# State-space layer of a fused transformer kernel: states on partitions instead of channels

## The chip, the cores and the metric

The kernel runs on one core of a Trainium2 chip as one launch. The metric is the device time of a run in microseconds (us), the median of the runs shown. The engines are TensorE (PE, its weight loads PEld), VectorE (DVE), ScalarE (ACT), GpSimd (POOL) and SyncE (SP, which issues most DMAs). SBUF and PSUM have 128 partitions; PSUM has 8 banks of 512 fp32 values per partition.

## What is computed

Sixteen sequences of 113 tokens (36 image patches, 77 text vectors) of width 256 pass four layers, each with a residual: attention, a mixture of 8 experts, a state-space layer and a quantised gated network. The change is in the third:

```python
xr = layernorm(h) @ in_proj_w.T + in_proj_b
x_in, res = split(xr, 2, axis=-1)                       # 256 channels each
xc = silu(causal_conv(x_in, conv_w, 4 taps) + conv_b)
delta, Bp, Cp = split(xc @ x_proj_w.T + x_proj_b, [64, 80], axis=-1)   # 64 + 16 + 16
delta = softplus(delta @ dt_proj_w.T + dt_proj_b)       # 256 channels
dA  = exp(delta[..., None] * A)                         # A = -exp(A_log), 16 states
dBu = delta[..., None] * Bp[:, :, None, :] * xc[..., None]
ys  = scan over time: state = dA * state + dBu          # per channel and state
y   = (ys * Cp[:, :, None, :]).sum(-1) + xc * D_param
h   = h + (y * silu(res)) @ out_proj_w.T + out_proj_b + x @ skip_proj_w.T + skip_proj_b
```

All is fp32 here, and the scan starts from zero at each sequence.

## The kernel before

The kernel is written engine by engine: every engine has its program in the order of the source, and semaphores counted hold them together. No scheduler reorders anything. The state-space layer goes through 8 groups of 2 sequences, so a group has N = 226 columns, and the 256 channels are two tiles (KT = 2) of 128 partitions. Before a group's scans come its turn (transposes), the input products, the convolution (8 products with diagonal matrices), the rank, B and C and delta products; they are done one or two groups ahead, between the scans of earlier groups.

A partition holds a channel. A group has 8 chunks of two states. In each chunk TensorE spreads the B rows of the two states over all partitions (`spread`, line 1868, bf16 in three parts), ScalarE takes two exponentials of 448 values into PSUM (`decays`, line 834), VectorE multiplies delta*x by B (`drives`, line 1358) and runs two scans of 452 (`scans`, line 1368), GpSimd multiplies the states by C (line 532) and in five chunks adds the two states (line 536), and TensorE adds the result into bank 6 with an identity product (`reduce`, lines 1881 and 1886). C is written to HBM and read back for all partitions (lines 457 and 461, on SP's queue). GpSimd also makes delta and delta*x for the next group (lines 512 and 514) and parts of the bf16 splitting (lines 503 and 507).

When all sums of a group are in bank 6, VectorE's gate (line 1374) multiplies them by silu(res), TensorE projects out (line 1902) on top of the skip product (lines 1892 and 1895), and VectorE adds that to the residual and takes statistics (lines 1379 and 1382). In the program of the next group the gate stands after the drive of chunk 1, ahead of its scans. In the seventh group VectorE also does the layernorm of the first twelve sequences for the next layer (from line 914). In the last group ScalarE and TensorE already normalise and transpose them (lines 723, 1758 and 727), and VectorE takes their maxima (line 1216).

Two places of the code tell the order best. VectorE's step is

```python
for c in range(CHUNKS):
    drives(g, c, par)
    if before and c == AT_GATE:
        gate(g - 1, 1 - par)
    scans(g, c)
    if before and c == AT_RESID:
        add_resid(g - 1)
```

and TensorE puts the convolution of later groups in halves around the last sum (`convolve(g + 2, (0,))` in chunk 7, `convolve(g + 1, (1,))` in chunk 0).

Of the kernel before, what the change touches and what calls it, by code (L numbers as in the profile page):

```python
# [10 lines left out]
F32 = mybir.dt.float32  # L11
# [6 lines left out]
P = 128  # L18
# [23 lines left out]
GB = 2  # L42
GROUPS = B // GB
N = GB * S
CHUNKS = STATES // 2
# [6 lines left out]
AT_REST, AT_MID, AT_LOW = 3, 5, 6  # L52
PAIRED = (0, 1, 2, 3, 7)
AT_SILU, AT_RANK, AT_RANK_OUT, AT_DT, AT_SOFTPLUS, AT_STEPS = 1, 2, 3, 3, 4, 5

AT_GATE, AT_OUT, AT_RESID = 1, 1, 2

AT_NORMALISE, AT_TURN, AT_COPY, AT_IN, AT_PAD, AT_CONV = 0, 4, 5, 5, 6, 7
OPENING = 1
AT_SKIP = (3, 4)  # L60
# [10 lines left out]
AT_EARLY = 4  # L71
# [10 lines left out]
C_REP = C_UP + S  # L82
C_E8 = C_REP + 32
# [31 lines left out]
def build(nc, a, out):  # L115
    ctx = ExitStack()
    with ctx:
# [29 lines left out]
        def decay_ps(n):  # L147
            return ps[:, 4 + n, 0:KT * N].rearrange("p (q s) -> p q s", s=S)
# [112 lines left out]
        bc_w = pl.take((KT, 96))  # L261
        bc_b = pl.take((1,), 96)
        dt_w = pl.take((D,), RANK)
        dt_b = pl.take((KT,))
        a_neg = pl.take((STATES,))
# [3 lines left out]
        outskip_b = pl.take((D,), 2)  # L269

        c_rows = [nc.dram_tensor(f"c_rows{n}", (STATES, N), F32).ap() for n in range(2)]
# [3 lines left out]
        pick = pl.take((32 * P // 2,), 96).bitcast(BF16).rearrange("p (j m) -> p j m", j=32)  # L275
        pl = Place(arena)
        xn3 = [pl.take((D,), S) for _ in range(GB)]
        x3T = [pl.take((KT, N)) for _ in range(2)]
        xpad = pl.take((KT, GB, TAPS - 1 + S))
        silu_res = [pl.take((KT, N)) for _ in range(2)]  # L280
        xc = [pl.take((KT, N)) for _ in range(2)]
        rankT = pl.take((N,), RANK)
        bc = pl.take((N,), 96)
        bc_rest = pl.take((N,), 96)
        bc_hi = pl.take((N // 2,), 96).bitcast(BF16)
        bc3 = [pl.take((N // 2,), 96).bitcast(BF16) for _ in range(2)]
        sp_abs = pl.take((KT, N))
        sp_relu = pl.take((KT, N))
        delta = [pl.take((KT, N)) for _ in range(2)]
        dx = [pl.take((KT, N)) for _ in range(2)]  # L290
        drive = [pl.take((2, KT, N)) for _ in range(2)]
        state = [pl.take((2, KT, N)) for _ in range(2)]
        c_all = [pl.take((STATES, N)) for _ in range(2)]
        read = [pl.take((2, KT, N)) for _ in range(2)]
        yT = pl.take((KT, N))

# [9 lines left out]
        def xg(j):  # L306
# [4 lines left out]
            if j == IN_GUQ + IN_XN2:  # L311
# [55 lines left out]
        proj_ps, proj_ready, dt_ps, softplus_ready = sem("proj_ps"), sem("proj_ready"), sem("dt_ps"), sem("softplus_ready")  # L367
        sp_step, bc_rest_ready, bc_mid_ready, bc3_ready, delta_ready, dx_ready = (sem("sp_step"), sem("bc_rest_ready"), sem("bc_mid_ready"), sem("bc3_ready"), sem("delta_ready"),
                                                              sem("dx_ready"))
        b_ps, decay_ready, c_out, c_in = sem("b_ps"), sem("decay_ready"), sem("c_out"), [sem("c_in0"), sem("c_in1")]  # L370
        drive_ready, state_ready, read_ready, read_used = sem("drive_ready"), sem("state_ready"), sem("read_ready"), sem("read_used")
        yT_ready, ssm_ps, resid3_ready = sem("yT_ready"), sem("ssm_ps"), sem("resid3_ready")
        pair_ready, entry_ready, xn4_dve = sem("pair_ready"), sem("entry_ready"), sem("xn4_dve")
# [12 lines left out]
        xmax_ready, xround, xclip, hround, hclip = sem("xmax_ready"), sem("xround"), sem("xclip"), sem("hround"), sem("hclip")  # L386
        gathered, resid2_ready = [sem(f"gathered{n}") for n in range(B // 4)], sem("resid2_ready")

        block = ctx.enter_context(nc.Block())


        @block.sync
        def _(sp):
# [40 lines left out]
            for dst, name in ((in_w, "in_w"), (in_b, "in_b"), (conv_w, "conv_w"), (conv_b, "conv_b"), (rank_w, "rank_w"),  # L434
                              (rank_b, "rank_b"), (bc_w, "bc_w"), (bc_b, "bc_b"), (dt_w, "dt_w"), (dt_b, "dt_b"),
                              (d_par, "d_par"), (out_w, "out_w"), (skip_w, "skip_w"), (outskip_b, "outskip_b")):
                sp.dma_start(dst, a[name]).then_inc(ssm_in, 16)
            sp.dma_start(raw_d, a["f_down"]).then_inc(ffn_d_in, 16)
            sp.dma_start(a_neg, a["a_log"].broadcast_to([P, STATES])).then_inc(ssm_in, 16)
# [10 lines left out]
            for n in range(B // 4):  # L450
                theirs = answers_e[4 * n * S:4 * (n + 1) * S].rearrange("(b s) d -> s b d", s=S)
                for rows in (slice(0, SROWS), slice(SROWS, S)):
                    sp.dma_start(xn2[rows, 4 * n:4 * n + 4, :], theirs[rows]).then_inc(gathered[n], 16)
            for g in range(GROUPS):
                par = g % 2
                sp.wait_ge(proj_ready, 4 * g + 2)
                sp.dma_start(c_rows[par], bc[STATES:2 * STATES, :]).then_inc(c_out, 16)
                sp.wait_ge(c_out, 16 * (g + 1))
                if g >= 2:
                    sp.wait_ge(read_ready, CHUNKS * (g - 1) + 2)  # L460
                sp.dma_start(c_all[par], c_rows[par].unsqueeze(0).broadcast_to([P, STATES, N])).then_inc(c_in[par], 16)
# [36 lines left out]
        def pool_ssm(pool):  # L498
            low = slice(64, 96)

            def without_high(g):
                pool.wait_ge(proj_ready, 4 * g + 4)
                pool.tensor_tensor(bc_rest, bc, bc_hi, ALU.subtract).then_inc(bc_rest_ready, 1)

            def without_mid(g, par):
                pool.wait_ge(bc_mid_ready, g + 1)
                pool.tensor_tensor(bc3[par][low, :], bc_rest[low, :], bc3[par][low, :], ALU.subtract).then_inc(bc3_ready, 1)

            def steps(g, par):
                pool.wait_ge(softplus_ready, g + 1)  # L510
                pool.wait_ge(xc_ready, KT * g + KT)
                pool.tensor_tensor(delta[par], sp_relu, sp_abs, ALU.add).then_inc(delta_ready, 1)  # L512
                pool.wait_ge(delta_ready, g + 1)
                pool.tensor_tensor(dx[par], delta[par], xc[par], ALU.mult).then_inc(dx_ready, 1)

            def step(g, par, c_loads, more=True):
                for c in range(CHUNKS):
                    k = g * CHUNKS + c
                    kp = c % 2
                    if more and c == AT_REST:  # L520
                        without_high(g + 1)
                    if more and c == AT_STEPS:
                        steps(g + 1, 1 - par)
                    if more and c == AT_LOW:
                        pool.wait_ge(read_ready, k + 2)
                        without_mid(g + 1, 1 - par)
                        pool.wait_ge(bc3_ready, g + 2)
                    if c == 0:
                        pool.wait_ge(c_in[par], c_loads)
                    pool.wait_ge(state_ready, 2 * k + 4)  # L530
                    pool.wait_ge(read_used, k + 1)
                    pool.tensor_tensor(read[kp], state[kp], c_all[par][:, 2 * c:2 * c + 2, :].unsqueeze(2).broadcast_to([P, 2, KT, N]), ALU.mult)\  # L532
                        .then_inc(read_ready, 1)
# [9 lines left out]
            with pool.Fori(0, (GROUPS - 2) // 2) as i:  # L543
                for half in range(2):
                    step(2 * i + 1 + half, 1 - half, 16 * i + 16 + 16 * half)
# [1527 lines left out]
```

## Time and profile before

| | us |
|---|---|
| runs | 754.22, 754.25, 750.54 |
| median | 754.22 |
| span of the profiled execution | 750.8 |
| TensorE busy | 674.9 |
| VectorE busy | 485.6 |
| ScalarE busy | 370.3 |
| GpSimd busy | 295.6 |

The profile gives the span, from the first to the last instruction, not the time of that execution as the runs are timed. Shares over the whole span mix stages with different limits; the state-space layer is the stretch from about 426 to 680 us. The granted TensorE clock is a mean over a stretch: 1.00 is 2.4 GHz and 0.50 is 1.2 GHz.

### The profile page before, as it was taken

The numbers are of one execution on the slowest core, as the hardware profiler recorded it, in microseconds if no ns is written. First come the engines' busy times: TensorE is split into PE (matmuls) and PEld (weight loads), VectorE is DVE, ScalarE is ACT, GpSimd is POOL, SyncE is SP. The second block draws the span as 40 slices with busy tenths as digits, with TensorE's granted clock in tenths as the row PEclk, the third lists the DMA queues.
The fourth block names the chain that finished last, engine by engine and source line by source line (L and its number), as shares of the span: only waits on it lengthen the run. The fifth ranks groups of instructions, "written<-read, shape, count | busy, mean of one in ns | idle before, by whom it ended". The sixth has DMA issues, their size and how long they took to land. (4 is left out here: it accounts for less than half of the span.)

```text
span 750.8 us, 12482 instructions
## 1 busy us (share of the span) xinstructions
PE 674.9 (90%) x4217; PEld 490.8 (65%) x4217; DVE 485.6 (65%) x872; ACT 370.3 (49%) x839; POOL 295.6 (39%) x249
## 2 busy tenths in 40 slices
PE   7889999998999998999996789999999995988786
PEld 5578888886566697999994565566566562444344
DVE  0566666666552224444224859999999999975886
ACT  0366666665311112222212556866866855724764
POOL 0011111110015103211111058888888886850526
PEclk9999999999999998999997879999999998898989
DMA  9900000000316137568534112202202202000003
GB/s 258 341 7 2 0 0 0 0 0 14 114 42 218 35 87 277 167 225 286 218 134 115 45 62 99 89 12 101 99 0 99 100 2 99 1 0 1 0 1 99
DMA packets 21002, 64.76 MB, mean 86 GB/s; under 512 B 4287, under 2 KB 12643, under 8 KB 16995
## 3 DMA queue, kind: packets, MB, share of 16 engines
q1 hardware_dynamic: 18851, 58.48, 23.0%
q0 software_dynamic: 2112, 5.77, 2.6%
q8 instruction: 24, 0.39, 0.2%
q14 instruction: 15, 0.12, 0.0%
HBM read 57.53 MB, written 6.70 MB: 86 GB/s over the span
## 5 line engine op out<-in xcount | busy, mean ns | idle before, releaser
L532 POOL TENSOR_TENSOR arena<-arena 128x904 f32<-128x904 f32 x64 | 124.6, 1947 | 34.7 <-DVE arena L1368 28.7
L1368 DVE TENSOR_TENSOR_SCAN arena<-ps,arena 128x452 f32<-128x452 f32 x128 | 133.6, 1086 | 7.0 <-ACT ps L834 2.1
L834 ACT ACTIVATE ps<-arena,sh_w 128x448 f32<-128x448 f32 x128 | 78.9, 631 | 57.7 <-DVE arena L1368 57.3
L1695 PE MATMUL ps<-work,arena 128*128 128x128 f32 x704 | 85.5, 281 | 3.6 <-DMA arena<-in_ex_w 3.6
L1695 PEld LDWEIGHTS ps<-work,arena 128*128 128x128 f32 x704 | 83.7, 197 | 4.4 <-ACT work L681 3.9
L607 ACT ACTIVATE work<-ps,work 113x113 f32<-113x113 f32 x256 | 66.5, 386 | 30.6 <-DVE work L974 30.6
L1358 DVE TENSOR_TENSOR arena<-arena,ps 128x904 f32<-128x904 f32 x64 | 69.0, 1078 | 12.1 <-PE ps L1868 11.9
L578 POOL DMA_INDIRECT answers_e<-work,slot_token x22 | 21.5, 979 | 126.2 <-DVE work L1145 126.2
L471 POOL TENSOR_TENSOR xT<-work 128x452 f32<-128x452 f32 x16 | 15.1, 942 | 139.1 <-DVE work L963 139.1
L1886 PE MATMUL ps<-arena,const 128*128 128x452 f32 x96 | 45.0, 593 | 12.9 <-POOL arena L532 12.9
L1141 DVE TENSOR_TENSOR work<-ps,work 128x512 f32<-128x512 f32 x22 | 15.2, 692 | 54.2 <-PE ps L1695 46.8
L1642 PE MATMUL ps<-xT,sh_w 128*128 128x452 f32 x128 | 50.3, 545 | 0.0
L1881 PE MATMUL ps<-arena,const 128*128 128x452 f32 x80 | 38.9, 568 | 11.4 <-POOL arena L536 10.9
L536 POOL TENSOR_TENSOR arena<-arena 128x452 f32<-128x452 f32 x40 | 45.8, 1144 | 3.1
L974 DVE TENSOR_REDUCE work<-ps 113x4 f32<-113x452 f32 x64 | 35.8, 621 | 11.5 <-PE ps L1496 11.5
L1703 PE MATMUL ps<-arena,work 128*128 x176 | 41.7, 380 | 0.8 <-DVE work L1145 0.8
L1642 PEld LDWEIGHTS ps<-xT,sh_w 128*128 128x128 f32 x128 | 23.8, 190 | 21.7 <-issue 20.8
L668 ACT ACTIVATE work<-ps 128x452 f32<-128x452 f32 x16 | 8.6, 547 | 55.3 <-PE ps L1642 55.3
L685 ACT ACTIVATE work<-ps 128x512 f32<-128x512 f32 x22 | 13.1, 597 | 45.9 <-PE ps L1695 45.9
L1502 PE MATMUL ps<-const,work 113*113 113x113 f32 x256 | 33.6, 264 | 1.7 <-ACT work L607 1.7
L1886 PEld LDWEIGHTS ps<-arena,const 128*128 128x128 f32 x96 | 17.3, 201 | 27.3 <-POOL arena L532 17.2
L1475 PE MATMUL ps<-work 128*128 128x113 f32 x256 | 32.6, 281 | 2.3 <-ACT work L601 1.7
(271 smaller groups left out, 1349.9 us busy)
## 6 DMA issues: line engine op xcount, KB each, us to landing
arena<-in_ex_w SPq DMA_DIRECT2D x22, 1024.0 KB, 5.4
arena<-c_rows SPq DMA_DIRECT2D x8, 1808.0 KB, 6.5
arena<-in_ex_w SPq DMA_DIRECT2D x8, 512.0 KB, 7.1
rows_in<-xn SPq DMA_DIRECT2D x4, 448.0 KB
xn<-answers_e SPq DMA_DIRECT2D x4, 448.0 KB
out<-resid SPq DMA_DIRECT2D x8, 224.0 KB
arena<-in_patches SPq DMA_DIRECT2D x3, 576.0 KB, 5.9
sh_w<-in_sh_w SPq DMA_DIRECT2D x1, 1536.0 KB, 12.5
```

The lines of the kernel that those rows point to most:

```text
L532: pool.tensor_tensor(read[kp], state[kp], c_all[par][:, 2 * c:2 * c + 2, :].unsqueeze(2).broadcast_to([P, 2, KT, N]), ALU.mult)\
L536: pool.tensor_tensor(read[kp][:, 0], read[kp][:, 0], read[kp][:, 1], ALU.add).then_inc(pair_ready, 1)
L607: last = act.activation(probs[:, r, j], ps[0:S, 3 + r, j * S:(j + 1) * S], ACT.Exp, bias=negmax[:, h:h + 1])
L834: act.activation(decay_ps(n)[:, :, 1:], delta[par].rearrange("p k (b s) -> p (k b) s", b=GB)[:, :, 1:], ACT.Exp, scale=a_neg[:, 2 * c + n: ...
L974: dve.tensor_reduce(negmax[:, 4 * r:4 * r + 4].unsqueeze(2), ps[0:S, 3 + r, 0:4 * S].rearrange("p (j s) -> p j s", j=4), AX.X, ALU.max, ne ...
L1358: dve.tensor_tensor(drive[kp], dx[par].unsqueeze(1).broadcast_to([P, 2, KT, N]), ps[:, 2 + kp, 0:2 * N].rearrange("p (n s) -> p n s", n=2) ...
L1368: dve.tensor_tensor_scan(state[kp][:, n].rearrange("p k s -> p (k s)"), decay_ps(n).rearrange("p q s -> p (q s)"), drive[kp][:, n].rearran ...
L1642: last = pe.matmul(ps[:, bank, 0:4 * S], sh_w[:, at + k * HID + m * P:at + k * HID + (m + 1) * P], xT2[:, k, bass.ds(g * 4 * S, 4 * S)], s ...
L1695: last = pe.matmul(ps[:, bank, m * ETILE:(m + 1) * ETILE], held, xgT[par][:, k, :], start=k == 0, stop=k == KT - 1, skip_group_check=True)
L1703: last = pe.matmul(ps[:, 6, 0:D], e_hT[par][:, m, :], down_w[:, bass.ds(e * HT * D + m * D, D)], start=m == 0, stop=m == HT - 1)
L1881: pe.matmul(ps[:, 6, 0:KT * N], ident, read[kp][:, 0].rearrange("p k s -> p (k s)"), start=False, stop=c == CHUNKS - 1, skip_group_check=T ...
L1886: last = pe.matmul(ps[:, 6, 0:KT * N], ident, read[kp][:, n].rearrange("p k s -> p (k s)"), start=False, stop=False, skip_group_check=True)
```

## The change

A partition now holds one of the 16 states and one of 8 channels; 32 such rounds cover the 256 channels. A group has 8 units; a unit is 4 rounds of 226 columns, so 904 values on each partition, and two units are a piece. For this, delta and delta*x of a group (128 partitions x 452) are written to HBM in four DMAs each (line 474 of the changed program), and read back in four pieces each (lines 485 and 493, taking turns), in which 16 partitions hold the same channel's rows. B and C come from products with repeated weights, so each partition has its own state's row; B is copied into PSUM bank 7 for VectorE's drives. An exponential covers 896 values, a scan 904. Three of the eight drives (units 3, 5 and 7) are GpSimd's. A readout multiplies the state by C in place. The sum over the 16 states is a product with 0 and 1 weights of 32 columns: four products per piece, one on each group of 32 output partitions. The bf16 splitting, the spread products, the pair sums and C's way through HBM go. All loops over groups are unrolled, x3T and silu(res) are held three times, six states and four drives are kept.

The pieces of the diff below are, in this order, the buffers, SP's program, and a group's step of GpSimd, ScalarE, VectorE and TensorE.

```diff
-        c_rows = [nc.dram_tensor(f"c_rows{n}", (STATES, N), F32).ap() for n in range(2)]
+        delta_rows = [nc.dram_tensor(f"delta_rows{n}", (P, KT * N), F32).ap() for n in range(2)]
+        dx_rows = [nc.dram_tensor(f"dx_rows{n}", (P, KT * N), F32).ap() for n in range(2)]
...
+            def wide_rows(rows, piece):
+                return rows.rearrange("(s c r) f -> s c (r f)", s=PIECES, r=4)[piece].unsqueeze(0).broadcast_to([STATES, PER, 4 * KT * N])
+
             for g in range(GROUPS):
                 par = g % 2
-                sp.wait_ge(proj_ready, 4 * g + 2)
-                sp.dma_start(c_rows[par], bc[STATES:2 * STATES, :]).then_inc(c_out, 16)
...
+                    sp.wait_ge(ready, g + 1)
+                    for r in range(4):
+                        sp.dma_start(rows[par].rearrange("(q r) f -> r q f", r=4)[r],
+                                     source[32 * r:32 * r + 32].rearrange("p k s -> p (k s)")).then_inc(written, 16)
+                for piece in range(PIECES):
...
+                    if before[0] >= 0:
+                        wait_landed(sp, delta_in, *before)
+                    if piece == 0:
+                        sp.wait_ge(delta_out, 64 * (g + 1))
+                    sp.dma_start(delta_wide[piece].rearrange("p k f -> p (k f)"), wide_rows(delta_rows[par], piece)).then_inc(delta_in[piece % 2], 16)
...
+                    sp.dma_start(dx_wide[piece].rearrange("p k f -> p (k f)"), wide_rows(dx_rows[par], piece)).then_inc(dx_in[piece % 2], 16)
...
+            def step(g):
+                drives(g, 3)
+                reads(g, 0)
+                reads(g, 1)
+                drives(g, 5)
+                reads(g, 2)
+                if g + 1 < GROUPS:
+                    steps(g + 1)
+                reads(g, 3)
+                drives(g, 7)
+                for c in range(4, UNITS):
+                    reads(g, c)
...
+            def step(g):
+                more, turn_next = g + 1 < GROUPS, g + 2 < GROUPS
+                for c in range(UNITS):
+                    if c == 6 and more:
+                        b_to_ps(g + 1)
+                    if c < UNITS - 1:
+                        decays(g, c + 1)
+                    elif more:
+                        decays(g + 1, 0)
                     if more:
+                        if c == 0:
+                            silus(g + 1)
+                        if c == 1:
+                            rank(g + 1)
+                        if c == 3:
                             softplus(g + 1)
+                            spread(g + 1)
...
+                for c in range(UNITS):
+                    if c + 1 < UNITS and c + 1 not in POOL_DRIVES:
+                        drives(g, c + 1)
+                    if g > 0 and c == AT_GATE:
+                        gate(g - 1)
                     scans(g, c)
+                    if g > 0 and c == AT_RESID:
+                        add_resid(g - 1)
...
+                if more:
+                    drives(g + 1, 0)
...
+            def reduce(g, piece):
+
+                k = g * UNITS + 2 * piece
+                pe.wait_ge(read_ready, k + 2)
+                for r in range(4):
+                    rows = slice(32 * r, 32 * r + 32)
+                    last = pe.matmul(ps[rows, 6, 0:KT * N], sum_up[:, piece, :], state[(k + r // 2) % STATES_HELD][:, r % 2, :], start=False,
+                                     stop=piece == PIECES - 1, tile_position=(0, 32 * r), skip_group_check=True)
+                last.then_inc(read_used, 1)
...
+            def step(g):
+                more, turn_next = g + 1 < GROUPS, g + 2 < GROUPS
+                if g > 0:
+                    skip(g - 1)
+                    reduce(g - 1, PIECES - 1)
+                if more:
+                    project_rank(g + 1)
+                if g > 0:
+                    project_out(g - 1)
+                if more:
+                    project_dt(g + 1)
+                open_sum(g)
+                reduce(g, 0)
+                if more:
+                    project_bc(g + 1)
+                if turn_next:
+                    turn(g + 2)
...
+                reduce(g, 1)
+                if turn_next:
+                    for half in range(2):
+                        project_in(g + 2, half)
...
+                reduce(g, 2)
+                if turn_next:
+                    convolve(g + 2)
```

Two places of the order follow. On TensorE, before, around the end of a group: the spread products are L1868, the sums L1886 (two states) and L1881 (one), the convolution L1840, the output product L1902.

```order
L1886 MATMUL ps<-arena,const 128x452 x2
L1840 MATMUL ps<-arena,xT 128x226 x4
L1868 MATMUL ps<-arena,xT 128x226 x2
L1881 MATMUL ps<-arena,const 128x452
L1840 MATMUL ps<-arena,xT 128x226 x4
L1868 MATMUL ps<-arena,xT 128x226 x2
L1902 MATMUL ps<-sh_w,arena 113x256 x4
```

The same place in the changed program: sums are L1917, the convolution L1875, the skip product L1924 and L1928, the rank product L1882, the output product L1935.

```order
L1917 MATMUL ps<-arena,xT 32x452 x4
L1875 MATMUL ps<-arena,xT 128x226 x8
L1924 MATMUL ps<-arena,ones 113x512
L1928 MATMUL ps<-sh_w,arena 113x256 x4
L1917 MATMUL ps<-arena,xT 32x452 x4
L1882 MATMUL ps<-arena,sh_w 64x226 x2
L1935 MATMUL ps<-sh_w,arena 113x256 x4
```

The whole convolution and the whole skip product now stand between the third and the fourth sum of a group; before, half a convolution stood on each side of the last sum, and the skip product in the middle of the group.

On GpSimd, before, in the first group: readouts are L532, pair sums L536, the splitting L503 and L507, delta and delta*x L512 and L514.

```order
L503 TENSOR_TENSOR arena<-arena 96x226
L532 TENSOR_TENSOR arena<-arena 128x904
L536 TENSOR_TENSOR arena<-arena 128x452
L532 TENSOR_TENSOR arena<-arena 128x904
L512 TENSOR_TENSOR arena<-arena 128x452
L514 TENSOR_TENSOR arena<-arena 128x452
L532 TENSOR_TENSOR arena<-arena 128x904
L507 TENSOR_TENSOR arena<-arena 32x226
```

The changed program there, one group: drives are L546, readouts L554, delta and delta*x L534 and L538.

```order
L546 TENSOR_TENSOR arena<-arena 128x904
L554 TENSOR_TENSOR arena<-arena 128x904 x2
L546 TENSOR_TENSOR arena<-arena 128x904
L554 TENSOR_TENSOR arena<-arena 128x904
L534 TENSOR_TENSOR arena<-arena 128x452
L538 TENSOR_TENSOR arena<-arena 128x452
L554 TENSOR_TENSOR arena<-arena 128x904
L546 TENSOR_TENSOR arena<-arena 128x904
L554 TENSOR_TENSOR arena<-arena 128x904 x4
```

A group now opens with the drive of unit 3, ahead of the readouts of units 0 and 1, and delta and delta*x of the next group stand after the readout of unit 2.

## Rows read from the trace of the kernel before

**Rows 1.** Page, part 5: line, engine, shapes, count | busy, mean ns | idle before.
```profile
L532 POOL TENSOR_TENSOR arena<-arena 128x904 f32<-128x904 f32 x64 | 124.6, 1947 | 34.7 <-DVE arena L1368 28.7
L1368 DVE TENSOR_TENSOR_SCAN arena<-ps,arena 128x452 f32<-128x452 f32 x128 | 133.6, 1086 | 7.0 <-ACT ps L834 2.1
```
**Rows 2.** Stretch: length, busy by engine (x instructions), granted clock, DMA share, GB/s.
```profile
core 0: us, PE busy (x) PEld busy (x) DVE busy (x) ACT busy (x) POOL busy (x), PEclk, DMA share, GB/s
540.00:560.00 20.00, 18.68 (x85) 13.37 (x82) 18.68 (x20) 12.93 (x23) 17.86 (x13) 1.00 0.18 72
```
**Rows 3.** Timeline of VectorE: start us, us, engine line, xcount [idle before].
```profile
470.36 0.62 DVE L1374 TENSOR_TENSOR arena<-ps,arena 128x452 f32<-128x452 f32 x1
...
624.65 0.90 DVE L914 TENSOR_TENSOR lnt<-stats 113x12 f32<-113x12 f32 x1
...
631.29 1.09 DVE L1358 TENSOR_TENSOR arena<-arena,ps 128x904 f32<-128x904 f32 x1
...
645.09 0.63 DVE L1374 TENSOR_TENSOR arena<-ps,arena 128x452 f32<-128x452 f32 x1 [0.27 <-PE ps L1881]
...
648.74 2.09 DVE L1368 TENSOR_TENSOR_SCAN arena<-ps,arena 128x452 f32<-128x452 f32 x2
650.74 0.67 DVE L1379 TENSOR_TENSOR resid<-ps,resid 113x512 f32<-113x512 f32 x1
...
652.11 1.08 DVE L1358 TENSOR_TENSOR arena<-arena,ps 128x904 f32<-128x904 f32 x1
...
675.78 0.63 DVE L1374 TENSOR_TENSOR arena<-ps,arena 128x452 f32<-128x452 f32 x1 [3.36 <-PE ps L1881]
```
**Rows 4.** Timeline of GpSimd.
```profile
625.47 1.98 POOL L532 TENSOR_TENSOR arena<-arena 128x904 f32<-128x904 f32 x1
627.41 1.14 POOL L512 TENSOR_TENSOR arena<-arena 128x452 f32<-128x452 f32 x1
628.63 1.13 POOL L514 TENSOR_TENSOR arena<-arena 128x452 f32<-128x452 f32 x1
```
**Rows 5.** Timeline of TensorE; an fp32 product is two records.
```profile
197.02 1.73 PE L1593 MATMUL ps<-xT,router_w 128*32 128x452 f32 x16
...
419.19 3.22 PE L1840 MATMUL ps<-arena,xT 128*128 128x226 f32 x16
...
440.81 5.01 PE L1840 MATMUL ps<-arena,xT 128*128 128x226 f32 x16 [1.84 <-ACT arena L781]
...
481.40 1.11 PE L1892 MATMUL ps<-sh_w,ones 2*113 2x512 f32 x2
...
483.59 1.03 PE L1895 MATMUL ps<-sh_w,arena 128*113 128x256 f32 x4
```
**Rows 6.** Timeline of ScalarE: the softplus of a group and a pair of exponentials.
```profile
481.81 0.76 ACT L820 ACTIVATE arena<-ps,sh_w 128x226 f32<-128x226 f32 x2
...
483.87 0.59 ACT L825 ACTIVATE arena<-arena 128x452 f32<-128x452 f32 x1
484.36 1.18 ACT L834 ACTIVATE ps<-arena,sh_w 128x448 f32<-128x448 f32 x2
```
**Rows 7.** Stretches of 2 us in the first broadcast of C; columns as in rows 2.
```profile
430.00:432.00 2.00, 0.00 (x0) 0.00 (x0) 1.26 (x2) 1.91 (x5) 0.53 (x1) 0.50 0.97 398
432.00:434.00 2.00, 1.54 (x7) 1.35 (x8) 0.95 (x1) 1.18 (x2) 0.40 (x1) 0.50 0.96 412
```
**Rows 8.** Line 446, loads of 128 KB: from issue to landing.
```profile
DMA to landing us min/median/max: 2.0/2.1/3.4
```
**Rows 9.** Timeline of ScalarE: the rank part of the first group.
```profile
426.33 0.43 ACT L806 ACTIVATE arena<-ps,sh_w 64x226 f32<-64x226 f32 x1
```
**Rows 10.** Stretches of 2 us around 444; columns as in rows 2.
```profile
442.00:444.00 2.00, 2.00 (x7) 1.80 (x6) 0.49 (x1) 0.00 (x0) 0.80 (x1) 0.50 0.00 0
444.00:446.00 2.00, 2.00 (x10) 1.90 (x9) 0.00 (x0) 0.11 (x1) 0.00 (x0) 0.81 0.00 0
```
**Rows 11.** Timeline of TensorE and ScalarE: a transposed block and its eviction.
```profile
661.37 0.94 PE L1758 MATMUL ps<-const,xn 113*128 113x113 f32 x8
...
662.34 0.93 ACT L727 ACTIVATE work<-ps 128x904 f32<-128x904 f32 x1 [0.79 <-PE ps L1758]
```

More of the change, by code:

```diff
@@ L516, in step @@
[L516 to L533, printed above, removed]
-                    if c in PAIRED:
-                        pool.wait_ge(read_ready, k + 3)
-                        pool.tensor_tensor(read[kp][:, 0], read[kp][:, 0], read[kp][:, 1], ALU.add).then_inc(pair_ready, 1)
@@ L538, in pool_ssm, with drives @@
[L538 to L546 removed]
+                pool.tensor_tensor(dx, delta, xc[g % 2], ALU.mult).then_inc(dx_ready, 1)
+            def drives(g, c):
+                k = g * UNITS + c
+                pool.wait_ge(bc_ready, g + 1)
+                wait_landed(pool, dx_in, g, c // 2)
+                if k >= DRIVES:
+                    pool.wait_ge(state_ready, k - DRIVES + 1)
+                pool.tensor_tensor(drive[k % DRIVES].rearrange("p k (m s) -> p (k m) s", m=KT),
+                                   unit_of(dx_wide, c).rearrange("p (q s) -> p q s", s=N),
+                                   bc[g % 2][:, 0, :].unsqueeze(1).broadcast_to([P, 2 * KT, N]), ALU.mult).then_inc(drive_pool, 1)
@@ L548, in _ @@
+            for g in range(GROUPS):
+                step(g)
         @block.gpsimd
@@ L1382, in add_resid @@
                     dve.bn_stats(stats[:, GB * g + q, :], resid[:, GB * g + q, :]).then_inc(stats_done, 1)
-            def step(g, par, more=True, before=True, turn_next=True):
-                for c in range(CHUNKS):
-                    drives(g, c, par)
-                    if before and c == AT_GATE:
-                        gate(g - 1, 1 - par)
+            def step(g):
[5 more added lines that the diff above has]
+                        gate(g - 1)
                     scans(g, c)
-                    if before and c == AT_RESID:
+                    if g > 0 and c == AT_RESID:
                         add_resid(g - 1)
@@ L1408, in dve_ssm @@
             dve.wait_ge(wqT_ready, 2 + 2 * FT + FT // 2)
-            for n in range(2):
-                dve.memset(decay_ps(n)[:, :, 0:1], 0.0).then_inc(entry_ready, 1)
+            for pair in range(2):
+                dve.memset(decay_ps(pair).rearrange("p (q s) -> p q s", s=S)[:, :, 0:1], 0.0).then_inc(entry_ready, 1)
             dve.wait_ge(entry_ready, 3)
             opening_steps()
-            step(0, 0, before=False)
-            with dve.Fori(0, (GROUPS - 4) // 2) as i:
-                for half in range(2):
-                    step(2 * i + 1 + half, 1 - half)
-            step(GROUPS - 3, 1)
-            step(GROUPS - 2, 0, turn_next=False)
-            step(GROUPS - 1, 1, more=False, turn_next=False)
-            gate(GROUPS - 1, 1)
+            drives(0, 0)
+            for g in range(GROUPS):
+                step(g)
+            gate(GROUPS - 1)
             add_resid(GROUPS - 1)
@@ L1821, in turn, with project_in @@
                 last.then_inc(x3T_ps, 1)
-            def project_in(g, par, half, first=False):
+            def project_in(g, half):
                 pe.wait_ge(x3T_ready, g + 1)
-                if not first:
+                if g > 0 and half == 0:
                     pe.wait_ge(softplus_ready, g)
@@ L1964, in pe_ssm @@
             turn(1)
-            spread(0, 0, 0)
-            step(0, 0, before=False)
-            with pe.Fori(0, (GROUPS - 4) // 2) as i:
-                for half in range(2):
-                    step(2 * i + 1 + half, 1 - half)
-            step(GROUPS - 3, 1)
-            step(GROUPS - 2, 0, turn_next=False)
-            step(GROUPS - 1, 1, more=False, turn_next=False)
-            reduce(GROUPS - 1, CHUNKS - 1, 1)
-            warm(pe, 0, WARM_GATE)
+            for half in range(2):
+                project_in(1, half)
@@ L1975, in pe_ssm @@
+            convolve(1)
+            for g in range(GROUPS):
+                step(g)
+            pe.wait_ge(x4T_ready, FG - 1)
+            skip(GROUPS - 1)
+            reduce(GROUPS - 1, PIECES - 1)
+            warm(pe, 2, WARM_GATE)
             project_out(GROUPS - 1)
-            warm(pe, 0, WARM_NORM)
+            warm(pe, 2, WARM_NORM)
         @block.tensor
```

515 lines of the change are left out of this document (237 added, 278 removed).

## Prediction

> **What bounds the kernel now.** I read the costliest groups first, then stretches of 20 us, then the timelines of VectorE, GpSimd, TensorE and ScalarE between the opening of the state-space layer (426 us) and its last gate (676 us). The scans have waited 7.0 us in all against 133.6 us of work, while GpSimd's readouts have waited 34.7 us, most of it for scans [rows 1]. In a steady stretch VectorE is busy 18.68 of 20 us, TensorE 18.68, GpSimd 17.86, and the clock is granted in full [rows 2]. So VectorE bounds the layer. The gates (state sum times silu, one per group) mark its pace: the first starts at 470.36, the seventh at 645.09, the eighth at 675.78 [rows 3]. The 174.73 between the first and the seventh are six groups and one early layernorm (624.65 to 631.29, 6.6) [rows 3]: 28.0 us a group.
>
> **What the change does to each engine.** I write d, s and r for the drive, scan and readout of a unit; a group has units 0 to 7, and a unit holds as many elements per partition as a chunk did (904). VectorE keeps five drives of 1.1 and has eight scans in place of eight pairs of 2.0 (start to start), a gate of 0.6, residual and statistics 1.4 [rows 3]: 23.5 a group against 27 now. A scan of 904 in one instruction is not in the trace; its two halves are the upper end, and the pair's own overlap leaves little under 1.9, so I take 2.0. GpSimd loses the pair sums and the splitting of B and C and gains three drives: 11 x 1.94, plus 2.35 for delta and delta*x [rows 4], is 23.7. Both have room under 28.0. The exponentials are the same elements: one of 896 costs between 0.63 (its half) and 1.18 (the pair) [rows 6]; I take 1.05.
>
> The state sum of two units is now four fp32 products with 32 columns each, on four column tiles. The router does eight of that form over 452 columns in 1.73 [rows 5] (an fp32 product is two records), so four cost 0.9. One after another they would cost 0.8 each, twice a product over 226, of which eight take 3.22 [rows 5]. TensorE then works some 20 us of a group: input, convolution and skip 3.2 each, the sums 3.6, the rest (ten products over 226 columns at 0.4, the output, the turn) an estimate of 6.6.
>
> New are the DMAs: per group eight small writes, then eight loads of 926 KB. The row broadcast of now has their form; it moves 398 and 412 GB/s in two stretches with the DMA engines 97 and 96% busy [rows 7], so a load takes L = 2.3 when they queue, and the first of them 1.8 more (a load of 128 KB lands after 2.1 [rows 8], of which 0.3 is data). Eight loads are 18.4 us of a group: no bound by themselves. [...]
>
> **The loops that set the new pace.** The loads make one. After r1 GpSimd runs d5 and r2 (three units with r1, 5.85), then delta (1.2); the write takes 3.0 with its issues; then come 1.8 and four loads until the second piece of delta*x lands. On that stands GpSimd's d3, ahead of r0 and r1 of the next group (3.9). Sum 15.8 + 4L = 25.0.
>
> TensorE's order makes a longer one. The convolution for two groups ahead stands behind the third sum, which needs r5; behind the convolution stands the whole skip product of this group; behind that the fourth sum, on which the gate waits; behind the gate on VectorE s1, and behind s1 GpSimd's train. Step by step: third sum 0.9 and a hop of 0.15; convolution 3.2; skip 3.2 (481.40 to 484.62); fourth sum 0.9 and a hop of 0.2 [rows 5]; gate and s1 2.6 [rows 3] and a hop of 0.1; then r1, d5, r2, delta, delta*x, r3, d7, r4, r5, which is 7 x 1.94 + 2.35 = 15.9 [rows 4]. Sum 27.2. ScalarE just fits: after s2 the exponential of 1.05 and the softplus of 2.64 (481.81 to 484.45) [rows 6] end about when r2 does.
>
> The clock adds to it. With the change TensorE has hardly more than the turn to do between the B and C products and the second sum, some 5 us. The trace shows what such a gap costs: after a pause of 1.84 [rows 5] the granted clock is 0.50 (1.2 of 2.4 GHz) and is back some 4 us into steady work (0.81 in the mean of 444 to 446) [rows 10]. The input products fall into that part. At half clock (3.2 for four) they push the padding, the last exponential, s7 and the drives behind it, until the gate comes 0 to 1.4 later. I take 0.6: **27.8 a group**, against 28.0.
>
> **The opening.** The rank part leaves ScalarE at 426.8 [rows 9], as now; the delta product takes until 427.9, and only then B and C run, at half clock (3.2), to 431.2; two evictions 0.9, softplus 2.64 [rows 6]: 434.7. VectorE has delta at 435.4 and delta*x at 436.0. Write 3.0: 438.4. The first delta piece lands at 442.5, the pieces of delta*x at 444.8, 449.4, 454.0, 458.6. GpSimd runs d3 from 449.4 and r0, so r1 starts at 453.3. Its train of 15.9 and TensorE's 8.55 later the first gate starts at 477.8, **7.4 later** than now. The second group's input and convolution products, which now interrupt group 0, are hidden in the wait for the loads.
>
> **The end.** Five groups of 27.8 put the sixth gate at 616.8. In the seventh group nothing is convolved, and VectorE is the bound: gate and s1 2.6, s2 2, residual 1.4, d4 1.1, s3 and s4 4, d6 1.1, s5 2, early layernorm 6.6, s6 and s7 4, then d0, d1, s0, d2 of the last group 5.3: seventh gate at 646.9. In the last group GpSimd starts r1 at 649.6, waits for s3 at 656.0 and ends r5 at 663.8. ScalarE's last exponential stands behind the eviction of the third transposed block, which needs the third sum: 1.1, transposes 0.94, eviction 0.93 [rows 11], exponential 1.05 and hops make 668.0; s7 670.0, r7 672.0, sum 1.1: last gate at 673.1. Now it is 675.78: **2.7 us earlier**. What follows it is untouched.
>
> The profiled execution's span is 750.8; its own time is not among the runs, whose median, 754.2, is 3.4 above it. From either the sum is -2.7: **751.5 us** as a median, 0.4% under. About 0.5% (750.4 to 758.0) is what a measurement of this kernel can tell from no change.
>
> **Rivals.**
> (a) *A shorter loop.* TensorE's ends are modelled and its runs overlap, so the 8.55 of its part may be too long, and the clock may hold: 25.5 to 27.0 a group, five times 0.8 to 2.3 less, 740 to 747.5. For it: GpSimd's and VectorE's sums of 23.7 and 23.5. Against: TensorE's order is fixed.
> (b) *The loads become the bound (slower).* The place is the second piece of delta*x on SP's queue, with d3 on GpSimd behind it. It decides from 15.8 + 4L = 27.8, that is L = 3.0 (308 GB/s). At 272 GB/s, L = 3.4: 29.4 a group (+8) and the opening 4.4 later: 764. For it: each load reads the same 58 KB sixteen times over, with writes between. Against: [rows 7].
> (c) *The clock stays at half through convolution and skip (slower).* +3 a group: 766.5. For it: each group now has a thin stretch. Against: from the second sum on TensorE has work for over 10 us.
> (d) *The 32-column products don't run four at a time, or pay for the change of form (slower).* In turn, two sums of the loop cost 2.3 more each: 32.4 a group, 774.5. If each of four changes of form on the loop cost half a sum, 0.45 (an estimate), it is 1.8 a group: 760.5. [...] Against both: the router's 1.73 [rows 5].
>
> **Chances and range.** Forecast case (27.0 to 28.6 a group, 747.5 to 755.5) 0.42; (a) 0.18; (b) 0.15; (c) 0.15; (d) 0.06, half of it the change of form; still faster than (a) 0.04. The range from 738 to 768 leaves out most of (d), the far ends of (b) and (c), and the last. Of the forecast case 0.16 lies over 0.5% faster and 0.26 within 0.5%: faster 0.38, same 0.26, slower 0.36. Cases of both signs hold most of it; the forecast's own range is 747.5 to 755.5.
>
> **What would show it.** The gates: 478, then each 27.8 later, the last at 673. Each waits for TensorE, which runs from the third sum through convolution and skip to the fourth without a pause. Loads of 2.3 each and a GpSimd that waits before r1 and not before d3 confirm the loop; sums of 0.9 confirm the column tiles. If VectorE is busy over 90% of a steady stretch, the loop was wrong and (a) holds. If the first gate is right and the pace wrong, what d3 and the convolution wait for tells (b) from (c). If GpSimd's instructions take longer than 1.94 beside the loads, all is longer.

## The result, and the profile after

The changed kernel takes **830.9 us** (median of 4 runs, 828.8 to 833.4) against 752.9 for the kernel before, a ratio of 1.105 (1.101 to 1.110). Forecast were 751.5 and a range that ended at 768: the time is outside it, on the slow side. The profiled execution has a span of 827.0. Against the sum of the forecast (748.1 as a span) the gates put the 78.9 us in these places:

```profile
496.26 0.62 DVE L1410 TENSOR_TENSOR arena<-ps,arena 128x452 f32<-128x452 f32 x1
...
681.44 0.62 DVE L1410 TENSOR_TENSOR arena<-ps,arena 128x452 f32<-128x452 f32 x1
...
718.72 0.62 DVE L1410 TENSOR_TENSOR arena<-ps,arena 128x452 f32<-128x452 f32 x1
...
751.16 0.63 DVE L1410 TENSOR_TENSOR arena<-ps,arena 128x452 f32<-128x452 f32 x1 [3.01 <-PE ps L1917]
```

These are the first, sixth, seventh and eighth gate on VectorE's timeline [rows 3]. The first comes at 496.3, not 477.8: 18.5. The next five groups take 185.2, which is 37.0 each, not 27.8: 46.2. From the sixth to the seventh it is 37.3, not 30.1, and on to the eighth 32.4, not 26.2: 13.4. After the last gate stand 75.8 us as against 75.0: 0.8.

The page of the changed kernel, the chain of waits and four of the costliest groups (columns as in [rows 1]):

```profile
DMA arena<-dx_rows 27%; PE ps L1731 9%; PE ps L1678 6%; PE ps L1739 4%; PE ps L1511 4%; ACT work L631 4%; PE ps L1697 3%; PE ps L1538 2%; DMA dx_rows<-arena 2%; SPq L474 2%; PE ps L1529 2%; PE ps L1482 2%; POOL resid L528 2%; PE ps L1517 2%; PE ps L1822 2%
...
L1404 DVE TENSOR_TENSOR_SCAN arena<-ps,arena 128x904 f32<-128x904 f32 x64 | 127.8, 2026 | 14.8 <-ACT ps L866 14.8
L554 POOL TENSOR_TENSOR arena<-arena 128x904 f32<-128x904 f32 x64 | 123.5, 1947 | 14.0 <-DVE arena L1404 14.0
L1391 DVE TENSOR_TENSOR arena<-arena,ps 128x904 f32<-128x904 f32 x40 | 43.1, 1095 | 109.0 <-DMA arena<-dx_rows 109.0
L546 POOL TENSOR_TENSOR arena<-arena 128x904 f32<-128x904 f32 x24 | 46.9, 1956 | 147.9 <-issue 92.9
```

The instructions cost what the forecast gave them: a scan of 904 2.03 us (2.0), GpSimd's units 1.95 (1.94), drives 1.10 (1.1). What is new is the waiting: VectorE's drives stood 109 us for the loads of delta*x. For GpSimd's drives the page names "issue" for the most part, but the same loads end the wait, as the next rows show. They are SP's queue, then GpSimd and VectorE, from one group's write to the next:

```profile
583.39 1.70 SPq L474 DMA_DIRECT2D delta_rows<-arena  x4
...
587.06 0.52 SPq L485 DMA_DIRECT2D work<-delta_rows  x1
...
593.55 0.52 SPq L485 DMA_DIRECT2D work<-delta_rows  x1
597.79 0.53 SPq L493 DMA_DIRECT2D arena<-dx_rows  x1
602.85 0.52 SPq L485 DMA_DIRECT2D xT<-delta_rows  x1
606.94 0.51 SPq L493 DMA_DIRECT2D arena<-dx_rows  x1
...
620.16 1.72 SPq L474 DMA_DIRECT2D delta_rows<-arena  x4
```
```profile
582.16 1.14 POOL L534 TENSOR_TENSOR arena<-arena 128x452 f32<-128x452 f32 x1
...
606.99 1.95 POOL L546 TENSOR_TENSOR arena<-arena 128x904 f32<-128x904 f32 x1 [10.04 <-issue]
608.91 3.82 POOL L554 TENSOR_TENSOR arena<-arena 128x904 f32<-128x904 f32 x2
615.11 1.96 POOL L546 TENSOR_TENSOR arena<-arena 128x904 f32<-128x904 f32 x1 [2.38 <-issue]
...
618.93 1.15 POOL L534 TENSOR_TENSOR arena<-arena 128x452 f32<-128x452 f32 x1
```
```profile
606.89 1.10 DVE L1391 TENSOR_TENSOR arena<-arena,ps 128x904 f32<-128x904 f32 x1 [5.08 <-DMA arena<-dx_rows]
```

A load is issued as soon as the one two pieces earlier has landed, so the issues at 593.55, 597.79, 602.85 and 606.94 tell when the first four loads of this group landed. At 606.9, with the fourth, both engines start to multiply. This is the loop of the loads that the prediction wrote as 15.8 + 4L, and the last wait is one that it did not have: delta to its end 1.2, writes up to the first load 3.7 (not 3.0), four loads 19.9 (not 11.0), d3 and r0 3.8, then r1, d5, r2 with a wait of 2.4 for the third piece 8.1. Together, from 582.16 to 618.93, it is 36.8. The wait for TensorE is gone from the gates in the steady groups; every engine has holes (columns as in [rows 2]):

```profile
540.00:560.00 20.00, 14.50 (x69) 9.72 (x68) 11.45 (x7) 8.57 (x15) 17.01 (x10) 0.86 0.93 207
...
592.00:600.00 8.00, 6.24 (x32) 4.01 (x31) 4.28 (x4) 6.70 (x9) 3.92 (x3) 1.00 1.02 223
```

VectorE is busy 11.45 of 20 us, before 18.68 [rows 2]. The second row is the answer to [rows 7]: the DMA engines are busy all the time (1.02), but move **223 GB/s**, where the broadcast of C moved 398 and 412. They are not idle between packets; each packet takes longer: with 7232 bytes a packet, 16 engines and a share of 1.02, 223 GB/s make it 0.53 us (an estimate from this row). At 223 GB/s the eight loads of a group take 33 of its 37 us, so what the forecast held to be "no bound by themselves" at 18.4 nearly is one.

### The profile page after: what moved, and what is told of

Its sections match the earlier page's. It is cut to its first block, busy times and chain, and to the rows that moved or that the text cites. A ratio compares the mean times of both kernels' runs of the same rounds, so it can differ in the third digit from the quotient of the medians.

```text
span 827.0 us, 12033 instructions
## 1 busy us (share of the span) xinstructions
PE 671.4 (81%) x4171; PEld 478.3 (58%) x4171; DVE 452.9 (55%) x788; ACT 350.2 (42%) x759; POOL 282.4 (34%) x217
## 3 DMA queue, kind: packets, MB, share of 16 engines
q1 hardware_dynamic: 29907, 106.65, 50.5%
## 4 chain that ended last, share of the span: by engine, by line
PE 41%; DMA 31%; DVE 8%; issue 6%; ACT 5%; POOL 4%; SPq 4%; POOLq 0%; DVEq 0%; ACTq 0%
DMA arena<-dx_rows 27%; PE ps L1731 9%; PE ps L1678 6%; PE ps L1739 4%; PE ps L1511 4%; ACT work L631 4%; PE ps L1697 3%; PE ps L1538 2%; DMA dx_rows<-arena 2%; SPq L474 2%; PE ps L1529 2%; PE ps L1482 2%; POOL resid L528 2%; PE ps L1517 2%; PE ps L1822 2%
## 5 line engine op out<-in xcount | busy, mean ns | idle before, releaser
L1404 DVE TENSOR_TENSOR_SCAN arena<-ps,arena 128x904 f32<-128x904 f32 x64 | 127.8, 2026 | 14.8 <-ACT ps L866 14.8
L554 POOL TENSOR_TENSOR arena<-arena 128x904 f32<-128x904 f32 x64 | 123.5, 1947 | 14.0 <-DVE arena L1404 14.0
L1391 DVE TENSOR_TENSOR arena<-arena,ps 128x904 f32<-128x904 f32 x40 | 43.1, 1095 | 109.0 <-DMA arena<-dx_rows 109.0
L546 POOL TENSOR_TENSOR arena<-arena 128x904 f32<-128x904 f32 x24 | 46.9, 1956 | 147.9 <-issue 92.9
L866 ACT ACTIVATE ps<-work,sh_w 128x896 f32<-128x896 f32 x48 | 48.2, 1010 | 86.3 <-DVE arena L1404 63.6
L1917 PE MATMUL ps<-arena,xT 128*32 128x452 f32 x256 | 43.9, 768 | 46.1 <-POOL arena L554 46.1
L503 POOL TENSOR_TENSOR xT<-work 128x452 f32<-128x452 f32 x16 | 15.1, 943 | 138.4 <-DVE work L995 138.4
L1935 PE MATMUL ps<-sh_w,arena 128*113 128x256 f32 x64 | 26.1, 578 | 30.4 <-DVE arena L1410 30.4
L1917 PEld LDWEIGHTS ps<-arena,xT 128*32 128x32 f32 x256 | 5.8, 125 | 60.2 <-POOL arena L554 53.6
L1866 PE MATMUL ps<-arena,sh_w 128*128 128x226 f32 x128 | 37.3, 462 | 2.7 <-ACT arena L796 2.7
L1866 PEld LDWEIGHTS ps<-arena,sh_w 128*128 128x128 f32 x128 | 32.1, 257 | 12.1 <-issue 6.5
L1935 PEld LDWEIGHTS ps<-sh_w,arena 128*113 128x113 f32 x64 | 16.3, 268 | 39.0 <-DVE arena L1410 34.7
```

The costliest lines, as they stand in the source:

```text
L546: pool.tensor_tensor(drive[k % DRIVES].rearrange("p k (m s) -> p (k m) s", m=KT), unit_of(dx_wide, c).rearrange("p (q s) -> p q s", s=N), ...
L554: pool.tensor_tensor(h, h, bc[g % 2][:, 1, :].unsqueeze(1).broadcast_to([P, 2 * KT, N]), ALU.mult).then_inc(read_ready, 1)
L866: act.activation(decay_ps(k % 2).rearrange("p (q s) -> p q s", s=S)[:, :, 1:], unit_of(delta_wide, c).rearrange("p (q s) -> p q s", s=S)[: ...
L1391: dve.tensor_tensor(drive[k % DRIVES].rearrange("p k (m s) -> p (k m) s", m=KT), unit_of(dx_wide, c).rearrange("p (q s) -> p q s", s=N), p ...
L1404: dve.tensor_tensor_scan(state[k % STATES_HELD].rearrange("p k f -> p (k f)"), decay_ps(k % 2), drive[k % DRIVES].rearrange("p k f -> p (k ...
L1866: last = pe.matmul(ps[:, 1 - m // KT, m % KT * N:(m % KT + 1) * N], in_w[:, k, m * P:(m + 1) * P], x3T[g % X3T_HELD][:, k, :], start=k == ...
```

## Why the loads run at half the rate

Four theories could explain it. P (places): the rate hangs on which partitions the sixteen DMA engines fill at the same time. Which engine carried a packet is not in the trace, so a run can only tell against P or leave it standing. A: rows that don't start at a multiple of 256 bytes. H: all engines reading the same few rows of HBM. S: shorter packets, or several loads in flight. The last three are tested by the first four runs; a time without a range beside it is that of one run.

**A plain row.** One row to 128 partitions, where the changed kernel repeats eight rows sixteen times.

```diff
-return rows.rearrange("(s c r) f -> s c (r f)", s=PIECES, r=4)[piece].unsqueeze(0).broadcast_to([STATES, PER, 4 * KT * N])
+return rows.rearrange("(s c r) f -> s c (r f)", s=PIECES, r=4)[piece][1:2].broadcast_to([P, 4 * KT * N])
```

> Every load fills the same 128 partitions with packets of the same 7232 bytes, but from one row (the second channel of the piece) broadcast to all partitions, in place of eight rows repeated sixteen times; so the partitions of the other seven channels get a wrong delta and delta*x. The work of all engines is the same. [...] Theory A (rows that don't start at a multiple of 256 bytes are read at half the rate: this row starts at 7232 plus a multiple of 57856): no change, 831. Theory H (the same few rows are read by all engines at once, now only one): no change or longer, 831 or more. Theory S (packets of 7232 bytes instead of 14464, or several loads in flight): no change, 831.

764.6 us (761.4 to 768.7), 1.018 (1.010 to 1.025) times the kernel before. A 4-us stretch of its trace:

```profile
593.00:597.00 4.00, 2.24 (x8) 1.14 (x8) 3.71 (x3) 3.96 (x7) 1.70 (x2) 1.00 1.03 432
```

Packets of the same size, number (29,907 on queue q1 in both runs) and destination now move 432 GB/s, which is 0.28 us a packet by the same estimate. A, H and S had no gain for this run; only P is left. The time is 8 us above the 740 to 757 that the author's other expectations give to loads of 2.2, which is taken up under the second bound.

**Other rows to the same places.** Each repetition reads one row further on, so a load reads 23 rows in place of 8. The partitions filled are the same; most of them get delta and delta*x of another channel.

```diff
+row = 4 * KT * N
+return bass.AP(rows.tensor, piece % 2 * PER * row, [[row, STATES], [row, PER], [1, row]])
```

> [...] Theory P (places in SBUF): no change, 4.1 to 4.5 us a load, a group of 37, 825 to 837. Theory H (a few rows read by all at once): 2.2 us a load and 740 to 757. Theory A (alignment) and theory S (packet size, loads in flight): no change, 831.

830.6 us, and

```profile
604.00:608.00 4.00, 0.20 (x2) 0.00 (x0) 0.00 (x0) 2.36 (x4) 0.00 (x0) 1.00 1.02 222
```

The time lies in P's 825 to 837. H falls: 23 rows are no faster than the same eight (222 and 223 GB/s), and the one row of the run before was read at 432.

**Aligned rows.** The buffers in HBM become 32 rows of 1920, and the write and the load take their 1808.

> The rows in HBM lie 7680 bytes apart in place of 7232, so that each starts at a multiple of 512 bytes; all else and all results are as in the changed kernel. Theory A (alignment of the rows): packets at twice the rate, 2.2 us a load, 740 to 757. Theories P, H and S: no change, 825 to 837.

831.2 us, and the loads move 218 GB/s:

```profile
592.00:600.00 8.00, 6.24 (x35) 4.78 (x34) 2.36 (x3) 6.21 (x10) 5.18 (x3) 0.99 1.02 218
```

A falls.

**Four rows, thirty-two times.**

```diff
-return ...[piece].unsqueeze(0).broadcast_to([STATES, PER, 4 * KT * N])
+return ...[piece][0:4].unsqueeze(0).broadcast_to([P // 4, 4, 4 * KT * N])
```

> Each load reads the first four rows of the piece, each group of four repeated 32 times, in place of eight rows sixteen times; the partitions of channels 4 to 7 get the delta and delta*x of channels 0 to 3. [...] Theories A and S: 831; theory H: 831 or a little less than that.

766.6 us, above the 740 to 757 for fast loads as with the plain row:

```profile
593.00:597.00 4.00, 2.89 (x9) 1.79 (x10) 2.89 (x2) 3.96 (x7) 1.83 (x1) 0.91 1.02 429
```

So it is not the repeating as such: 32 repetitions of four rows move 429 GB/s, 16 of eight rows 223. What differs is the shape of the pattern. P is still standing, but that the shape acts through the places filled together, and why some of them should be slow, is not shown by these runs.

**Other places.** By P the rate can change again when a load fills the partitions in another order. Here a partition holds channel p div 16, and a load is eight transfers to 16 neighbours:

```diff
+for c in range(PER):
+    parts = slice(STATES * c, STATES * (c + 1))
+    sp.dma_start(delta_wide[piece][parts]..., wide_rows(delta_rows[par], piece, c)).then_inc(...)
```

> A partition holds channel p div 16 and state p mod 16, and each load is eight transfers of 16 partitions, one row to 16 neighbours, one packet an engine; every result is as in the changed kernel. [...] Theory O (an engine is fast only into the partitions that a plain row deals it, and has half the rate into all others, whoever else writes): packets of 0.54, 4.1 to 4.5 a load, 825 to 850, the issues of 0.42 each hidden.

1000.4 us:

```profile
640.00:650.00 10.00, 0.52 (x3) 0.11 (x1) 1.02 (x1) 2.36 (x4) 0.00 (x0) 0.78 1.05 138
```

138 GB/s with busy engines (share 1.05), so not a fixed half for every other place (theory O, 825 to 850) but a third of 432. The control has the same eight transfers, to partitions 8 apart (`slice(c, P, PER)`), with state and channel placed as in the changed kernel:

> [...] If it is the small transfers that cost in the run before, this one is as long as that.

891.7 us, and this run has another bound: SP takes 0.62 us for each of these issues (4.95 for the eight of a load, one load behind the other), and the DMA engines are busy only 0.69 of the time.

```profile
590.00:600.00 10.00, 4.49 (x20) 2.32 (x20) 4.17 (x4) 2.44 (x4) 3.06 (x2) 0.84 0.69 185
```

If the rate holds with full queues, its 185 at 0.69 would be 268, an estimate: small transfers are not what brings the run before to 138, and the places are: by this estimate one row to 16 partitions 8 apart has nearly twice the rate of one row to 16 neighbours.

**Does it matter what is filled when?** The next runs leave nothing out of the computation. Partitions 0 to 63 hold channels 0 to 3, the others 4 to 7, and a load is two transfers of 64 partitions:

```diff
+for half in range(2):
+    parts = slice(P // 2 * half, P // 2 * (half + 1))
+    sp.dma_start(delta_wide[piece][parts]..., wide_rows(delta_rows[par], piece, half)).then_inc(...)
```

> State and channel of a partition are dealt out anew: partitions 0 to 63 hold channels 0 to 3, partitions 64 to 127 channels 4 to 7, and within a half four neighbours hold four channels of one state. Each load is two transfers of 64 partitions (four rows, sixteen times over); every result is as in the changed kernel. [...]

824.2 us, loads at 233 GB/s, where the changed kernel has 223. P stands with that, and so does a theory R: what is slow is not where the engines write but that partitions are filled by a pattern that repeats sixteen times. Against R speaks the pair of runs above: in both, one row is repeated over 16 partitions, and where these lie decides between 138 and some 268. Then a transfer of eight rows, meant to put half of the engines behind the others, goes ahead of each group's loads. It moves 231 KB from HBM to HBM, whose data nobody uses; that it puts engines behind is not in the trace.

```diff
+skew_from = bass.AP(rows_in.tensor, 0, [[7680, 8], [1, 4 * 4 * KT * N]])
+sp.dma_start(skew_to, skew_from).then_inc(rows_out, 16)
```

> [...] Theory R: the loads stay at 4.1 to 4.5, the extra transfer costs some 1 us a group on top, 835 to 845.

817.7 us (814.8 to 822.9): 1.090 (1.083 to 1.097). That is under R's 835 to 845, and far from the 764.6 of the plain row. The gain is small (6.5 us on the one run before), and it isn't the same in every group (columns as above):

```profile
490.00:500.00 10.00, 5.30 (x24) 3.08 (x23) 6.21 (x6) 2.77 (x6) 3.68 (x2) 0.76 1.03 234
...
642.00:652.00 10.00, 6.99 (x21) 4.21 (x18) 7.10 (x8) 4.51 (x7) 5.81 (x4) 0.67 1.03 273
...
712.00:722.00 10.00, 5.48 (x20) 3.57 (x20) 7.63 (x9) 6.50 (x11) 6.37 (x4) 0.58 1.03 286
```

A transfer of 32 packets of 7232 bytes in its place, into unused places of partitions 64 to 95, did no better:

```diff
-sp.dma_start(skew_to, skew_from).then_inc(rows_out, 16)
+sp.dma_start(skew_to, wide_rows(delta_rows[par], 0, 1)[0:8]).then_inc(rows_out, 16)
```

> [...] Theory O: no change from the run with halves alone, 507 ns, 820 to 830.

825.4 us. With the late skip product (below) it is 823.0 (821.4 to 827.5), 1.099 (1.094 to 1.104):

> The same, and TensorE runs the skip product behind the fourth state sum and the rank product. Theory P: 752 to 790, at the lower end level with the kernel before, as the run with a plain row and the late skip (752.8) is the floor of this. Theory O: 812 to 825.

Both times lie in O's ranges, and the second is above P's 752 to 790. But in one group of the last run, and in that one alone, the loads got to 340 GB/s:

```profile
526.00:536.00 10.00, 10.00 (x36) 5.66 (x34) 8.35 (x9) 4.94 (x9) 6.99 (x4) 0.73 1.02 340
...
560.00:570.00 10.00, 5.46 (x15) 3.54 (x14) 5.96 (x6) 3.38 (x6) 5.52 (x3) 0.72 1.02 228
```

The same places, filled by the same transfers, took data at 228 and at 340 GB/s, which a fixed rate for a place (theory O) does not allow. So the places of a load don't decide alone, which speaks for P, by which the order in time matters too; but a transfer ahead of each group did not bring the fast rate about in the others. Whether it puts engines out of step at all is not in the trace. P is what these runs leave standing, and no more.

## The second bound: TensorE's order

With fast loads (plain row) a group takes 29.6 us (481.1 to 629.3 for five), still 1.8 over the forecast. TensorE, ScalarE and VectorE there, from the third sum to the gate:

```profile
558.62 0.97 PE L1917 MATMUL ps<-arena,xT 128*32 128x452 f32 x8
559.51 3.32 PE L1875 MATMUL ps<-arena,xT 128*128 128x226 f32 x16
564.60 1.11 PE L1924 MATMUL ps<-arena,ones 2*113 2x512 f32 x2 [1.76 <-ACT arena L816]
565.64 2.97 PE L1928 MATMUL ps<-sh_w,arena 128*113 128x256 f32 x8
568.54 1.61 PE L1917 MATMUL ps<-arena,xT 128*32 128x452 f32 x8
```
```profile
562.46 1.28 ACT L816 ACT_TABLE_LOAD   x1
563.76 0.79 ACT L816 ACTIVATE arena<-ps,sh_w 128x226 f32<-128x226 f32 x2
```
```profile
570.23 0.63 DVE L1410 TENSOR_TENSOR arena<-ps,arena 128x452 f32<-128x452 f32 x1 [2.52 <-PE ps L1917]
```
```profile
566.00:568.00 2.00, 2.00 (x8) 1.44 (x6) 1.22 (x2) 1.54 (x2) 1.29 (x1) 0.62 0.97 409
568.00:570.00 2.00, 2.00 (x10) 0.20 (x8) 0.00 (x0) 0.00 (x0) 2.00 (x2) 0.53 1.06 445
```

The skip product shares bank 0 with the gate values of the group two ahead, and waits until ScalarE has read them out (`res_ready`). ScalarE gets to that after an exponential and a table load of 1.28: TensorE pauses 1.76, the granted clock is 0.62 and 0.53 behind the pause (1.00 is full speed), and the skip product and the fourth sum take 1.0 and 0.6 longer than at full clock (1.99 in the run below, 0.97 in the first row).

The convolution has ended by then, so the forecast's path over the third sum and the convolution isn't the one that sets the pace. Followed back from the gate of the next group, the chain of waits goes over the second sum, the input products, the padding, the exponential of unit 7 and s7 to ScalarE, which then has the exponential of unit 1, the table load and the silu ahead of the skip product (start us, us, engine, line):

```profile
582.84 1.74 PE ps L1917 x8
584.57 2.94 PE ps L1866 x8
...
588.57 0.94 ACT ps L866
...
589.63 2.05 DVE arena L1404
...
592.79 1.28 ACT L816
594.09 0.80 ACT arena L816 x2
...
594.93 1.11 PE ps L1924 x2
```

To test whether the place of the skip product is the bound, it goes behind the fourth sum and the rank product:

```diff
 if g > 0:
-    skip(g - 1)
     reduce(g - 1, PIECES - 1)
 if more:
     project_rank(g + 1)
 if g > 0:
+    skip(g - 1)
     project_out(g - 1)
```

> The loads with a plain row (of which the partitions of seven channels get a wrong delta and delta*x, as before) and the skip product behind the fourth sum. Theory T: loop of TensorE 24, loop of the loads 15.8 + 4 x 2.2 = 24.6, VectorE's own work 23.5: a group of 24.6 to 26 and 735 to 748. If the loop of TensorE was not the bound: 757 to 768.

752.8 us; the gates stand at 479.1 and 614.6, which is 27.1 a group. Theory T (TensorE's order is the bound once the loads are fast) is right in that the skip product ahead of the fourth sum held the pace, by 2.5 us a group. The chain above is not the loop over the third sum and the convolution that it names. The time is 5 above its range, because the loop of the loads, which takes over, is 27.5 (write to write) and not 24.6. SP, TensorE's skip product, GpSimd's d3, and two stretches:

```profile
542.10 1.72 SPq L474 DMA_DIRECT2D delta_rows<-arena  x4
...
545.79 0.36 SPq L485 DMA_DIRECT2D work<-delta_rows  x1
...
569.60 1.71 SPq L474 DMA_DIRECT2D delta_rows<-arena  x4
```
```profile
559.27 1.99 PE L1928 MATMUL ps<-sh_w,arena 128*113 128x256 f32 x8
```
```profile
558.84 1.95 POOL L546 TENSOR_TENSOR arena<-arena 128x904 f32<-128x904 f32 x1 [3.43 <-issue]
```
```profile
547.00:551.00 4.00, 3.89 (x20) 3.40 (x24) 1.21 (x1) 1.76 (x4) 4.00 (x3) 0.87 0.72 273
551.00:555.00 4.00, 4.00 (x24) 2.93 (x16) 2.99 (x2) 2.65 (x4) 3.23 (x2) 1.00 1.01 422
```

From the first issue to the fourth landing pass 13.0 us, 1.8 + 4 x 2.3 = 11.0 was the term: the queue runs full (422) only from the second load on. On slow loads the same move has nothing to win:

> As the run before, and TensorE runs the skip product of a group behind its fourth state sum and the next group's rank product, in place of ahead of the sum. In the run with a plain row a group took 30.0 us, gate to gate, and the chain went from the gate over two scans, GpSimd's train, the third sum and the convolution to the skip product, which waited 1.8 us for ScalarE's last silu and took 4.1. Theory T (that loop of TensorE's is the bound once the loads are fast): without skip and its wait the loop is some 24, the loads' loop of 26.1 is next, and the time is 738 to 752, below the kernel before. If GpSimd, VectorE or ScalarE was the true bound at 30.0, no more than 1 us a group is won: 757 to 775.

817.3 us (813.9 to 818.9) against 817.7: nothing. The expected 26.1 for the loads' loop is 15.8 + 4 x 2.3 + 1.1, with 1.1 for the extra transfer. Theory T's times had taken the loads for fast, which they weren't, and so they missed; that nothing is won fits it: the place of the skip product isn't the bound while the loads are.

## Why the prediction was wrong

- **Failed: the load, "L = 2.3 when they queue", and with it the place of the bound.** The price came from a plain row broadcast [rows 7], said to have the loads' form. It had not: 128 repetitions of one row there, 16 repetitions of eight rows here. L measured 4.1 to 5.1 between landings, and the first load took 6.5 (forecast 4.1). Rival (b) named the place (the second piece of delta*x, d3 behind it), the loop and the point from which it decides (L = 3.0); the loop comes to the measured 36.8 with the measured terms and the wait for the third piece. But its price stopped at L = 3.4 without a row behind it, and so the range ended 63 us short; its ground (the same 58 KB read sixteen times, writes between) was not the cause: other rows left the rate at 222, and the plain row had 432 with the same writes between. With a row of another form as its only source, L should have had a far end of its own, and the range with it.
- **Right: the costs of the instructions,** as above. The exponential took 1.01 (1.05). A sum of two units takes 0.97 at full clock (0.9), with 32 columns on four tiles at once: rival (d) falls.
- **Wrong path: TensorE's loop, 27.2 + 0.6.** With fast loads a group takes 29.6, and the chain runs over the second sum, the input products and ScalarE, not over r5, the third sum and the convolution. "Without a pause" was wrong: the skip product waits for ScalarE's table load and silu. The 0.6 for the clock stood on the right path up to s7 (the second sum took 1.74 in place of 0.97); behind the wait the clock cost another 1.6. Rival (c) had a low clock at the skip product; the convolution it named ran at full clock (3.32). The forecast read the order on TensorE, but not the bank that the skip product shares.
- **Opening.** The first load is issued at 437.7 (forecast 438.4): delta was ready 1.4 early, and the write took 3.6 in place of 3.0, so two small errors partly cancel. With slow loads GpSimd starts at 457.6 instead of 449.4, and the first gate is 18.5 late; with a plain row it is at 481.1, 3.3 late.
- **End.** The forecast's gain of 2.7 doesn't come: with fast loads and the late skip the last gate is at 675.1, now 675.8 [rows 3]. So even with the loads free of the half rate and the skip product moved, in a run that computes seven of eight channels wrongly, the new layer is level with the old one. No version here beats the kernel before.

## What to carry to other kernels

Loads of the same size moved 432 GB/s from one plain row and 223 from eight rows repeated, so the bandwidth read from one DMA held for its access pattern only: before costing a load by a neighbour's GB/s, compare how both spread rows over partitions (first dimension of source and destination). Here a busy DMA share near 1 (1.02) at half the GB/s went with a pattern of 16 repetitions, whether it read 8 rows (223) or 23 (222). And when a step is moved into a loop between engines, check every buffer it shares, PSUM banks included, for who must have read it first.

## What was not expected of the hardware

With busy engines loads of one or of four rows to 128 partitions moved 419 to 432 GB/s, the other patterns 218 to 240, and 16 neighbours at a time 134 to 138 (stretches of 4 to 10 us), into the same bytes of SBUF. The cost of an issue on SP went with the pattern too: 0.3 to 0.4 us for the plain row, 0.5 to 0.6 for eight rows repeated, 0.62 for 16 partitions 8 apart. With an extra transfer ahead of each group's loads the rate rose in some groups only, up to 340 (228 in another group of the same run).
